# A stream of unread products on TensorE in the waits behind the last scan

**Trace summary.** How to read it: one execution, slowest core, us unless ns; L and a number is a source line. 1 busy time by engine, 2 the same in 40 slices (tenths; PEclk the granted TensorE clock), 3 DMA queues, 4 the chain that set the end, 5 groups by cost and what they waited for, 6 DMA issues and landing times.

```text
span 607.4 us, 10512 instructions
## 1 busy us (share of the span) xinstructions
PE 552.6 (91%) x3760; PEld 444.6 (73%) x3760; DVE 478.7 (79%) x719; ACT 465.9 (77%) x848; POOL 468.1 (77%) x370
## 2 busy tenths in 40 slices
PE   6799999999999999999999999999997999796355
PEld 3467777877877787978797787878696879684234
DVE  3488899769789967997779968997799889985642
ACT  2598687689888969988898979896998688514332
POOL 1257868877889968999689968997899979985333
PEclk9999999999999999999999999999998999899587
DMA  3512312232122312132124113131203222000000
GB/s 100 210 35 73 101 73 71 90 106 70 70 90 60 115 70 88 38 97 110 39 88 105 71 70 107 10 148 71 86 21 88 79 80 87 0 2 18 0 17 18
DMA packets 21857, 43.62 MB, mean 72 GB/s; under 512 B 2882, under 2 KB 16686, under 8 KB 17710
## 3 DMA queue, kind: packets, MB, share of 16 engines
q1 hardware_dynamic: 21806, 42.96, 21.2%
HBM read 40.58 MB, written 2.37 MB: 71 GB/s over the span
## 4 chain that ended last, share of the span: by engine, by line
PE 60%; ACT 16%; DVE 12%; issue 6%; POOL 5%; DMA 0%; SPq 0%; ACTq 0%; DVEq 0%; POOLq 0%
PE dbx_ps L1439 14%; PE y_ps L1458 11%; DVE hs L1061 6%; PE f_ps L1351 5%; ACT dA L739 5%; PE dbx_ps L1431 4%; PE gr_ps L1508 4%; PE f_ps L1537 3%; PE gr_ps L1489 2%; ACT dbx_tok L751 2%; PE f_ps L1396 2%; POOL hc L522 2%; PE f_ps L1531 1%; ACT L739 1%; ACT L678 1%
## 5 line engine op out<-in xcount | busy, mean ns | idle before, releaser
L522 POOL TENSOR_TENSOR hc<-hs,C_rep 128x1024 f32<-128x1024 f32 x128 | 303.7, 2376 | 65.3 <-DVE hs L1061 56.3
L739 ACT ACTIVATE dA<-dt_rep,A_neg 128x512 f32<-128x512 f32 x256 | 180.1, 714 | 6.9 <-DVE hs L1061 4.0
L1061 DVE TENSOR_TENSOR_SCAN hs<-dA,h_last,dbx_ps 128x512 f32<-128x512 f32 x128 | 160.0, 1269 | 24.4 <-PE dbx_ps L1431 14.5
L1061 DVE TENSOR_TENSOR_SCAN hs<-dA,dbx_ps 128x512 f32<-128x512 f32 x128 | 153.8, 1212 | 31.1 <-PE dbx_ps L1431 17.8
L1439 PE MATMUL dbx_ps<-sel_B,x_tok 128*128 128x128 f32 x1280 | 172.0, 279 | 3.9 <-DVE hs L1061 3.0
L1439 PEld LDWEIGHTS dbx_ps<-sel_B,x_tok 128*128 128x128 f32 x1280 | 156.6, 192 | 23.1 <-issue 12.5
L1458 PE MATMUL y_ps<-ident,hc 128*128 128x128 f32 x1024 | 147.5, 275 | 1.6 <-POOL hc L522 1.5
L1458 PEld LDWEIGHTS y_ps<-ident,hc 128*128 128x128 f32 x1024 | 120.0, 142 | 2.6 <-POOL hc L522 2.2
L751 ACT ACTIVATE dbx_tok<-x_tok,Bdt_tok 128x256 f32<-128x256 f32 x192 | 94.8, 499 | 2.8 <-PE dbx_ps L1431 2.8
L1431 PEld LDWEIGHTS dbx_ps<-ident,dbx_tok 128*128 128x128 f32 x384 | 45.6, 144 | 33.3 <-DVE hs L1061 22.2
L1431 PE MATMUL dbx_ps<-ident,dbx_tok 128*128 128x128 f32 x384 | 60.0, 283 | 10.2 <-DVE hs L1061 9.0
(11 more groups left out here) (241 smaller groups left out, 764.5 us busy)
## 6 DMA issues: line engine op xcount, KB each, us to landing
C_rep<-C_dram SPq DMA_DIRECT2D x32, 1024.0 KB, 4.8
x_front<-in_L_attn_x_dram SPq DMA_DIRECT2D x8, 256.0 KB, 2.9
x_epi<-in_L_attn_x_dram SPq DMA_DIRECT2D x8, 256.0 KB, 2.9
dt_raw<-dt_dram SPq DMA_DIRECT2D x7, 256.0 KB, 5.5
out_dram<-out_sb SPq DMA_DIRECT2D x7, 256.0 KB, 2.3
hs<-in_L_attn_in_proj_w_dram SPq DMA_DIRECT2D x1, 256.0 KB, 2.6
C_dram<-ssm_rows SPq DMA_DIRECT2D x8, 32.0 KB, 1.6
out_dram<-out_sb SPq DMA_DIRECT2D x2, 128.0 KB, 1.8
```

The source lines that it names most:

```text
L522: G.tensor_tensor(hc[:, j % HC_RING, :, :], hs[:, j % H_RING, :].rearrange("p (m t) -> p m t", m=BLKS), C_rep[:, at:at + 1, :].broadcast_t ...
L739: A.activation(dA[:, j % DA_RING, m, :], dt_rep[:, :], ACT.Exp, scale=A_neg[:, m, n:n + 1]).then_inc(dA_ready, 1)
L1061: V.tensor_tensor_scan(h, dA[:, j % DA_RING, m, :], dbx_ps[:, m, :], first, ALU.mult, ALU.add)\
```

**Timings so far.**

| what | before |
|---|---|
| median of 3 runs | 610.55 us (608.72 to 611.6) |
| profiled execution, its own time | 609.08 us |
| its span | 607.4 us |
| TensorE busy in the span | 552.6 us (91%) |
| mean granted clock | 0.971 |
| TensorE's wait before the transposes of chunk 0 | 10.7 us |
| TensorE's wait before the transposes of chunk 2 | 2.3 us |
| TensorE's wait before the transposes of chunk 4 | 7.5 us |

**Task.**

```python
def reference(x, ...):            # x: 4 x 1024 x 128, fp32
    r = mamba(x) + x              # D_INNER 256, 16 states, 4 taps
    x = layernorm(x + layernorm(r) * gamma + beta)
    xq, wq = fp4(x), fp4(w)       # per block of 16: scale = amax / 6, round to the FP4 grid
    h = silu(xq @ gate_q.T) * (xq @ up_q.T)         # 352 wide
    y = fp4(h) @ down_q.T
    return layernorm(x + y)

def fp4_quant_dequant(x):
    scale = max(max(|block|) / 6, 1e-12)
    return GRID[searchsorted(MID, |x / scale|)] * sign(x) * scale
```

**Patch.** Two streams of products are put ahead of `t_hq_transposed(0)` and ahead of `(2)`, and a third ahead of `(4)`: nine, three and seven fp32 products of 128x128 by 128x512, each started and stopped by itself, so that each overwrites the bank. They read `ident` and the gated tokens of the last half tile, which are complete by then, and write `y_ps[:, 0, :]` (the first two streams) and `dbx_ps[:, 0, :]` (the third), which nothing reads until something else has been written there. They wait on no semaphore and signal none. Nothing else is changed.

```diff
+            gated_tokens = gate_z[:, LAST % 3, 0, :]
+
+            def turn_over(bank, times):
+
+                for _ in range(times):
+                    T.matmul(bank, ident[:, :], gated_tokens, start=True, stop=True)
+
...
             out_proj(LAST, 0)
             out_proj(LAST, 1)
-            for c in range(CH):
-                t_hq_transposed(c)
+            turn_over(y_ps[:, 0, :], 9)
+            t_hq_transposed(0)
+            t_hq_transposed(1)
+            turn_over(y_ps[:, 0, :], 3)
+            t_hq_transposed(2)
+            t_hq_transposed(3)
             down_residual(LAST - 1)
             t_down(0)
             t_down(1)
             x1q_transposed(LAST)
             for c in range(CH):
                 t_gate_up(CH + c)
+            turn_over(dbx_ps[:, 0, :], 7)
             t_hq_transposed(CH)
             t_hq_transposed(CH + 1)
             t_down(2)
```

**Estimate beforehand.** The end is bound by a chain through TensorE, which idles 10.73 and 7.53 us and resumes at half speed; savings of 2.9 and about 1.4 us, summed as 4.2 of 610.55, give 606.6 us, between 604.9 and 609.4.

**Outcome.** The kernel now needs 0.58% less time.

| what | before | after |
|---|---|---|
| median of 7 runs | 610.69 us (608.68 to 611.78) | 606.57 us (605.29 to 608.41) |
| ratio to before | | 0.9942, 95% interval 0.9918 to 0.9966 |
| profiled execution, its own time | 609.08 us | 608.41 us |
| its span | 607.4 us | 606.7 us |
| mean granted clock in it | 0.971 | 0.987 |

The kernel became faster by 4.1 us, by the interval 2.1 to 5.0 us. The profiled execution of after is the slowest of its seven, and its span is only 0.7 us shorter than that of before. Two things have to be taken apart before its rows can be read.

What follows compares the result with a forecast made beforehand.

Steps and rivals of the forecast that it cites:

- the first part: Output projection to residual and down product: full speed saves on transposes, residual and 24 down-product records, together 2.9 us.
- the second part: Behind the third stream: faster transposes and twelve records, but TensorE waits for GpSimd's last pair; about 1.4 us left.
- The likeliest case: First wait: clock held, the second stream starts at about 569.7 and ends at 572.2, before chunk 2 at 572.70.
- the weak place: 3.0 us idle behind the first stream; if the clock falls there, 1.4 to 3 us of the total gain are left.
- the sum of 4.2 us: Total forecast gain at the kernel's end, 2.9 us and about 1.4 us, of 610.55 us.
- The other side, 612 us: Clock stays low for the second stream, its products at 1.71 us each push the path back 2.9 us; slower: 0.06.

**Why the prediction was right, and what in it was off.**

**The main cause.** The change made the kernel 4.1 us faster (610.69 to 606.57 us, ratio 0.9942, 0.9918 to 0.9966) because 19 long products keep TensorE's clock at 2.4 GHz, or bring it back sooner, for the work that stands on the path behind three waits of TensorE on GpSimd. With the clock back at full speed, the residual product behind the second wait went from 1.71 to 0.86 us and the down product from 3.94 to 2.68 us. Shown by the control: with the same 19 products in the same places cut from 512 columns to 8, the clock fell in the long waits as in the kernel before, and the time was 610.32 us, ratio 0.9998 (0.9987 to 1.0008). The Trainium skill says in "TensorE: Matmul & The Clock Gate", section "What's actually happening", that "the default state is throttled, and activity releases the throttle"; the traces agree, with 0.50 granted from 564 to 568 us in the first wait before and 1.00 up to its end with twelve products in it.

**What bounds the stretch, and what is bought there: right.** Call the time from the last output projection to the last output drain the tail, and cut it where the activations of the last half tile are transposed (`x1q_transposed(LAST)`): the first part holds the first two streams, the second part the third. The prediction said that the path behind the last scan runs through TensorE, idle for 10.73 and 7.53 us and then at half speed, and that the streams buy speed, not overlap. In the trace after, the residual product went from 1.71 to 0.86 us, the 24 records of the down product from 3.94 to 2.68, and the transposes of chunks 4 and 5 from 1.54 to 0.87.

**The likeliest case, that the clock holds in the first wait: not so in the trace after.** The prediction took it as the likeliest case, by which the second stream starts at full speed and fits, and named the 3.0 us left behind nine products as the weak place. In the profiled execution the clock fell just there, 2.7 us after the stream had ended (568.21 to about 570.9). The second stream ran partly at half speed, 3.40 us for three products that take 2.6, and held up the transposes of chunk 2 by 1.0 us. The first part of the tail gave 1.85 us, not 2.9; the 0 to 1.6 us that the prediction gave for this case was a little low. With twelve products in the first stream, and 0.44 us of rest, the clock held at 1.00 and the part gave 2.75 us, close to the 2.9; the prediction halved the transposes from 1.54 to 0.77 us, and at full speed they took 0.87 us. With the first two streams alone another execution lost nearly all of it: the clock fell at about 570.3, came back after 577, and the part gave 0.33 us. So the sum of 4.2 us stands for an execution whose clock holds, and even there the trace gave 3.9 us (48.19 to 44.29), while the profiled execution of the change gave 2.99 us. That the two medians lie 4.1 us apart, within 0.1 us of the sum, is in part luck: the executions of one kernel differ by about 2 us for reasons ahead of the change (see what stays open).

**The second part: right mechanism, size off.** The prediction put it at 1.4 us; it gave 1.14 us, and 1.16 us with the third stream alone (23.43 against 24.59 us). The limit was named rightly: GpSimd brings the last pair late and TensorE then waits 0.79 us for it. By the rows of before the last transposes could move from 598.58 to 597.38 us on the chain, 1.20 us. They start at 597.92 us in the trace after, whose second part starts 0.46 us later, so that they moved by 1.12 us. The rest of the 1.4 us would have had to come behind that, and there is hardly anything: the first transposing records of the last pair take 0.58 us before and 0.56 us after, as the clock was coming back there before too (0.53 from 598 to 599 us, 1.00 from 599 to 600 us), and ScalarE's two drains take 0.88 us in both. The chain, before and then after:

```profile
598.58 0.58 PE gr_ps L1681 x3
```

```profile
597.92 0.56 PE gr_ps L1681 x3
```

**How the parts add up.** With twelve products in the first stream the tail is 3.9 us shorter than that of before, and the median 4.5 us lower (606.18 against 610.64, ratio 0.9932, 0.9916 to 0.9948). The tail is read from one execution of each kernel and the median from many, and the executions of a kernel differ by more than the 0.6 us between the two. The third stream alone gave a ratio of 0.998 (0.9968 to 0.9992), the first two alone 0.9975 (0.9961 to 0.999); added, 0.45%, against the 0.58% of all three, within the intervals.

**The other side, 612 us: did not come.** It wanted the clock low for the whole second stream with nothing won behind. It named 612 us for that, and the slowest of the seven runs of the change took 608.41 us. The worst execution seen, profiled with the first two streams alone, had the stream at 5.12 us and its transposes 2.5 us late, but the clock was back at 577.2 us, before the residual and the down product, and these with the transposes of chunk 2 gave more than that back (0.86, 2.68 and 0.65 us against 1.71, 3.94 and 1.54). Its first part was still 0.33 us shorter than before. In that trace, then, what the clock gave back covered the loss. No run leaves out the second stream by itself, so its own worth isn't shown.

**What stays open.** Why the clock falls at 570.9 us in one execution and at 570.3 in another, with the same 3.0 us of rest, isn't shown; no trace marks what the chip looks at. The Trainium skill, same page and section, states that the window which is looked at is free-running and isn't reset when the kernel starts, and gives this as the reason why the transition point varies. The two moments of the fall would fit that, and no run here shows the reason. How often the clock falls in the timed runs can't be read either, since only one execution of each kernel has rows. Their mean clocks and times hint at it: 0.993 in two runs of after at 605.3 us, 0.986 and 0.987 in three at 607.6 to 608.4. The twelve runs of the first two streams alone spread in the same way, from 0.976 with spans of 609.0 to 609.3 us in three runs to 0.984 with 605.2 to 605.8 us in three.

Whether short products would hold the clock if there were enough of them to fill the wait isn't shown either: the control changed the length of each product and with it the time that the streams fill.

How much of the 4.1 us comes from the mix of executions isn't shown. In three of the six traces the first products take 0.6 to 1.3 us longer and the clock falls once near 28 us, for about 0.95 us more; in the other three neither happens. Of 29 further runs of before, 21 have a mean clock of 0.968 and spans of 608.3 to 609.8 us, and eight have 0.971 or 0.973 and spans of 607.2 to 608.0 us; the trace of before is one of the shorter kind, while the kernel with short products, whose trace has both, reads 0.968. The shortest span of before is 607.2 us and that of after 603.6 us, the longest 609.8 and 606.7 us: 3.6 and 3.1 us apart, less than the 4.1 us between the medians.

**What to carry to other kernels.**

A serial tail behind a dense kernel is a place to look for a fallen clock; price each TensorE piece on its chain at both levels before counting anything else as the gain. Fill such a wait with products until shortly before the real work arrives: a rest of 0.44 us held the clock in the first wait and one of 1.5 us in the third, and a rest of 3.0 us lost it in two traces. A filler that starts after a fallen clock costs twice its length (5.12 against 2.6 us for three products), so place it where it fits at half speed, or where what follows wins that back. And compare two traces from a common instruction just ahead of the change on, not by their spans.

**What the runs showed of the hardware.**

- A rest of 3.0 us on TensorE between a stream and the next work was enough for the clock to fall in two traces, after about 2.7 us and 2.3 us of idling. A rest of 1.5 us before the transposes of chunk 4 was followed by no fall in the three traces with the third stream.
- In the kernel with short products the clock fell about 1.1 us after the last of 18 short products (561.97 to about 563.1), and so 3.0 us after the output projection, as in the kernel before (558.17 to about 561.4 us, 3.2 us), although the profile calls the engine busy to 98 to 100% in the 2 us up to 562.
- Shortly behind a wait of 2.6 us near the kernel's start, with TensorE at work again, the clock fell in three of six traces (0.85, 0.80 and 0.77 granted from 24 to 30 us, against 1.00 in the others). It costs about 0.95 us: from the work behind this wait to the last output projection it is 529.75 to 529.77 us in the traces without the fall and 530.68 to 530.71 us in those with it. In the same three traces that work already starts later, at 27.3 to 27.7 us against 26.4 to 26.8, because eight records at about 8.4 us took 4.52 to 5.05 us in place of 3.77 to 3.96. Together the last output projection starts at 558.0 to 558.4 us in the three and at 556.1 to 556.6 in the others, a scatter of about 2 us that has nothing to do with the change and is half of what the change brought. Why the eight records differ, and whether the later start brings the fall, isn't shown.
- The granted clock in the rows isn't a safe reading for the first microseconds: it reads 1.00 from 4 to 8 us, but four transposing records of 128x128 took 1.09 us at 5.0 us and 0.60 us at 16.7 us in the trace before.
- The clock falls at two places ahead of the tail as well: 0.72 granted from 460 to 466 us and 0.83 from 520 to 530 us in the trace before. The change leaves both as they are (0.98 from 400 to 500 us and 0.96 from 500 to 540 us, before and after).
- The transposes follow the clock like other products: six records took 1.54 us at 0.50 and 0.87 us at 1.00.
